# Attention and expert kernel: ScalarE's exponentials of step n moved ahead of its eviction of step n-2

### What is the reference?

```python
x  = h                                    # 4 x 512 x 128, float32
xn = layernorm(x)
q, k, v = xn @ Wq, xn @ Wk, xn @ Wv       # 16 heads of 64
probs = softmax(q . k * 0.125)            # per batch and head, 512 x 512
s  = layer_norm(xn + (probs . v) @ Wo) * gamma + beta
y  = sum over the top 2 of 8 experts: w * down(silu(gate(xn)) * up(xn))   # inner size 352
out = x + s * silu(y)
```

### Which lines change?

In each of the 31 units after the first, ScalarE's queue has the exponentials of the unit's first step, `exps(n)`, ahead of its eviction of tr0 for the unit before, `copy_probsT(n - 2)`; before they stood the other way round. No other queue and no instruction changes. In unit 0 there is no such eviction.

```diff
                 if u + 1 < UNITS:
                     q_high(u + 1)
                     k_high(u + 1)
+                exps(n)
                 if u >= 1:
                     copy_probsT(n - 2)
-                exps(n)
                 if u + 2 < UNITS and u != 3:
                     copy_v(u + 2, first_bank(u))
                 if u >= 1:
                     copy_probsT(n - 1)
```

### Where does the old version spend its time?

One profiled execution on the slowest core, in us unless ns is written; L12 is line 12 of the kernel. 1 busy time (PEld: TensorE's weight loads), 2 busy tenths in 40 slices (PEclk: granted clock), 3 DMA queues, 4 the chain that ended last, 5 costly groups with the idle time before them and its releaser, 6 DMA issues.

```text
span 651.8 us, 10768 instructions
## 1 busy us (share of the span) xinstructions
PE 579.0 (89%) x3288; PEld 417.9 (64%) x3288; DVE 418.3 (64%) x815; ACT 372.1 (57%) x866; POOL 276.7 (42%) x369
## 2 busy tenths in 40 slices
PE   3369989999997799999999999789599999999993
PEld 2347757777675466667667766466576667777661
DVE  4474988677655233333367896879488657797653
ACT  2365757777766133333277765457367766777650
POOL 5033236666666000000056776853836443444430
PEclk9698999999999699999999998979799999999998
DMA  6854467955444111111145553344434444565500
GB/s 214 205 137 99 98 186 197 236 145 146 122 114 121 42 49 50 50 54 51 31 106 132 147 136 79 83 118 117 106 95 108 107 98 97 122 143 125 114 0 17
DMA packets 51862, 71.64 MB, mean 110 GB/s; under 512 B 8928, under 2 KB 24288, under 8 KB 51680
## 3 DMA queue, kind: packets, MB, share of 16 engines
q1 hardware_dynamic: 49056, 64.13, 39.7%
q0 software_dynamic: 2752, 6.82, 3.7%
HBM read 12.26 MB, written 8.32 MB: 32 GB/s over the span
## 4 chain that ended last, share of the span: by engine, by line
PE 69%; DVE 9%; POOL 7%; issue 7%; ACT 3%; DMA 2%; SPq 1%; POOLq 0%; DVEq 0%; ACTq 0%
PE tr L914 13%; PE misc L925 13%; PE score L955 9%; PE score L899 8%; PE score L900 7%; PE tr L975 4%; PE misc L935 3%; DVE exp_bias L669 3%; POOL probs L333 3%; PE misc L963 2%; PE misc L856 2%; PE misc L858 2%; PE misc L857 2%; ACT probs L440 2%; POOL up_w L354 2%
## 5 line engine op out<-in xcount | busy, mean ns | idle before, releaser
L333 POOL TENSOR_SCALAR probs<-probs,inv_sum 128x512 f32<-128x512 f32 x256 | 174.9, 694 | 295.1 <-DVE inv_sum L676 294.9
L669 DVE TENSOR_REDUCE exp_bias<-score 128x2 f32<-128x1024 f32 x128 | 155.8, 1217 | 64.2 <-PE score L900 64.2
L440 ACT ACTIVATE probs<-score,exp_bias 128x512 f32<-128x512 f32 x256 | 173.5, 686 | 28.6 <-DVE exp_bias L669 26.1
L914 PE MATMUL tr<-ident,probs 128*128 128x128 f32 x1024 | 141.1, 281 | 15.6 <-POOL probs L333 15.5
L914 PEld LDWEIGHTS tr<-ident,probs 128*128 128x128 f32 x1024 | 121.1, 145 | 31.2 <-POOL probs L333 20.4
L899 PE MATMUL score<-k_hi_stack,q_stack 128*128 128x512 f32 x256 | 115.0, 449 | 11.9 <-DMA k_lo_stack<-k_lo 10.3
L925 PE MATMUL misc<-probsT,v 128*64 128x512 f32 x512 | 117.0, 599 | 0.9 <-DVE probsT L686 0.9
L900 PE MATMUL score<-k_lo_stack,q_stack 128*128 128x512 f32 x256 | 103.3, 404 | 0.0
L686 DVE COPY probsT<-tr 128x512 f32<-128x512 f32 x128 | 87.3, 682 | 22.9 <-PE tr L914 22.3
L452 ACT ACTIVATE probsT<-tr 128x512 f32<-128x512 f32 x128 | 76.5, 597 | 38.8 <-PE tr L914 38.6
L899 PEld LDWEIGHTS score<-k_hi_stack,q_stack 128*128 128x128 f32 x256 | 49.7, 194 | 42.2 <-issue 25.3
(11 more groups left out here) (134 smaller groups left out, 740.1 us busy)
## 6 DMA issues: line engine op xcount, KB each, us to landing
k_hi_stack<-k_hi SPq DMA_DIRECT2D x128, 128.0 KB
k_lo_stack<-k_lo SPq DMA_DIRECT2D x128, 128.0 KB
q_stack<-q_hi SPq DMA_DIRECT2D x64, 128.0 KB
q_stack<-q_lo SPq DMA_DIRECT2D x64, 128.0 KB
sorted_rows<-rows POOLq DMA_DIRECT2D x4, 640.0 KB, 8.7
rows<-sorted_rows SPq DMA_DIRECT2D x39, 64.0 KB, 1.9
results<-probsT SPq DMA_DIRECT2D x39, 64.0 KB, 1.5
wqkv<-gate_up_in SPq DMA_DIRECT2D x1, 1408.0 KB, 6.8
```

Of the source, the lines that this page charges most:

```text
L333: nc.gpsimd.tensor_scalar(probs[:, kind, it, :], probs[:, kind, it, :], inv_sum[:, kind, it:it + 1], 1.0, ALU.mult, ALU.mult)\
L440: nc.scalar.activation(probs[:, kind, it, :], score[:, it, :], ACT.Exp, bias=exp_bias[:, kind, it:it + 1], accum_out=exp_sum[:, kind, it:i ...
L669: nc.vector.tensor_reduce(exp_bias[:, kind, its], score[:, its, :], AX_X, ALU.max, negate=True)\
L914: last = nc.tensor.transpose(tr[j][:, jt * P:(jt + 1) * P], probs[:, kind, it, jt * P:(jt + 1) * P], ident[:])
```

### What were the times without the change?

| | |
|---|---|
| median of 3 runs | 653.86 us (653.73 to 653.98) |
| profiled execution | 653.86 us, span 651.8 us |
| granted TensorE clock, mean | 0.961 |
| PE busy | 579.0 us (89%) |
| DVE busy | 418.3 us (64%) |
| ACT busy | 372.1 us (57%) |
| POOL busy | 276.7 us (42%) |
| chain that ended last | PE 69%, DVE 9%, POOL 7%, issue 7%, ACT 3% |

### Faster or slower?

New time over old: 1.0124, so slower.

The changed kernel takes 662.64 us (median of 4 runs, 661.56 to 663.17); the kernel before took 653.92 us in the same comparison. By these medians it is slower by 8.7 us. The estimated ratio is 1.0124 (95% interval 1.0098 to 1.0149), a little under the ratio of the medians and worth 8.1 us; one of the four runs before took 656.12 us. The direction was forecast, the size was not: 658.2 us was predicted, with 661.5 us as the upper end.

What follows compares the result with a forecast made beforehand. The prediction took TensorE to bound the kernel where the change acts. It summed 653.9 + 6.0 lost in saturated units - 1.5 given back at gaps = 658.4 us, and stated 658.2 us, range 655.3 to 661.5, chance of slower 0.85.

Steps and rivals of the forecast that it cites:

- TensorE pays for every wait in its queue: Before and after the expert stage TensorE is busy through whole units of about 14 us; added waits are paid in full.
- ScalarE's timetable: In a saturated unit, exponentials start at 539.80 and 540.47, the tr0 eviction at 541.13 instead of 539.80, ending near 541.73.
- The wait in a unit, taken as 0.25 us: At the next transposes into tr0, TensorE starts 0.15 to 0.35 us late in a saturated unit; 0.25 taken.
- The strongest case for a faster kernel in the forecast: Bubble under 0.05 us a unit, earlier exponentials shorten every unit between 327 and 500 us: 651.5 us; chance of faster 0.07.
- Which units lose, and how much, taken as 24 alike: About 24 of the 31 touched units are saturated and lose 0.25 us each: 6.0 us lost.
- What comes back, taken as 1.5 us: Where TensorE has gaps, between 327 and 500 us, earlier exponentials give back 0.47 us at three or four places.
- The sum: Whole kernel: 653.9 + 6.0 - 1.5 = 658.4 us, with 658.2 us then predicted.

### Why the direction was right and the size was wrong

**The main cause.** The change makes ScalarE's eviction of a transpose bank (tr0) end too late for the weight load of TensorE's next transposes into the same bank, in nearly every unit, and TensorE is the engine without slack. The eviction is late because two exponentials now stand ahead of it in ScalarE's queue. A saturated unit takes 14.30 instead of 14.00 us. With the eviction put between the two exponentials, the first of them still early, the unit took 14.00 us again and the kernel 655.9 us, against 654.95 us for the unchanged kernel run beside it. With the eviction moved 1.14 us later still, the unit took 1.15 us more and the kernel 692.5 us. The rival cause is that exponentials at another time cost by themselves, through the other engines. It would have given 14.15 us in the first case and 14.30 us still in the second.

**TensorE pays for every wait in its queue: right.** The prediction read this from units in which TensorE was busy for all of 14.00 us, and the slope of 1.15 us for 1.14 us of lateness bears it out.

**ScalarE's timetable: right.** The eviction was forecast 1.33 us later than before; measured from the start of the k copy it moved from +0.50 to +1.82 us, 1.32 us.

**The wait in a unit, taken as 0.25 us: a little small.** It measured 0.30 us: 0.10 us of idle array, and 0.20 us because the weights are no longer loaded early and the transposes no longer begin while the last projection matmul ends. This split is read from two timelines and was not tried by itself. The eviction ended 0.04 us before TensorE had worked off its queue, so who compares only those two moments finds no loss. The weight load is what must be in time. The strongest case for a faster kernel in the forecast was that the eviction lands within what TensorE has queued and so costs under 0.05 us a unit; it did land there, and the unit lost 0.30 us all the same. The Trainium skill, "TensorE: Matmul & The Clock Gate", section "Architectural detail: the array is 16× 32×32, not 1× 128×128", says that TensorE's queue can pull a weight load ahead of matmuls in flight. The traces agree: the load began 0.26 us before TensorE was free in the kernel before, and 0.07 us after in the changed one.

**Which units lose, and how much, taken as 24 alike: this is the step that failed.** The prediction put one price, 0.25 us, on 24 units, a gain on three or four, and nothing on the three or four that are left of the 31. Twenty periods grew by about 0.30 us, 6.0 us together, just what 24 times 0.25 had given; that the two agree is in part luck, too many units at too low a price. But three other periods grew by 1.6 us together (0.63, 0.61 and 0.40 us), and the last two units by 1.4 us. Where there is no q, k or v projection left to do, TensorE has nothing with which to hide a late eviction. And where the row maxima come late, the eviction now waits for them, since it stands behind the exponentials: in the last unit TensorE stood for 1.58 us on it. The new order in the last two units alone made them 1.43 us longer in the trace, and the kernel took 656.41 us against 654.95 us. The periods of 0.63 and 0.61 us more are those in which VectorE does the routing. That late maxima are the cause there is read from the chain of waits and was not tried by itself; that the order is the cause is shown, as with the eviction between the exponentials they grew by only 0.25 and 0.18 us.

**What comes back, taken as 1.5 us: near.** The periods with gaps gave back 1.1 us. With the new order in three units with gaps only, the sum of their periods was 66.74 us, against 67.61 to 67.75 us in three traces with the old order there. The step was right in kind and somewhat large.

**The sum.** The forecast added 6.0 and took off 1.5, which is +4.5 us and 658.4 us; 658.2 us was then stated. The two traces show +6.0, +1.6, +1.4 and -1.1 us, which is +7.9 us. With the 0.25 us of the period with the expert stage, which varies by more than that from run to run, it is 8.2 us.

**The rest.** The other 1.3 us of the spans' difference arise in the first 49 us, ahead of anything the change touches. The granted clock was 1.00 from 40 to 48 us before, and 0.53 and 0.61 in the two halves after, much of it at 1.2 rather than 2.4 GHz. With the change in the last two units alone the same 1.3 us appeared there too. Executions of the unchanged kernel beside it lay between 652.94 and 656.47 us with clocks from 0.951 to 0.962. Three of the four runs of before in the first comparison lay at 653.7 to 654.0 us, so up to about 1 us of the 8.7 us measured there may be this. It does not bring the change into the predicted sum: 7.9 us is well over the 4.5 us of that sum.

### What carries over to other kernels?

When a queue is reordered, compute for each moved item that TensorE waits for when TensorE's weight load would start, not when its array runs dry; here 0.04 us to spare still cost 0.30 us. Then list the units that lack part of the usual work (the last ones, those with extra work on another engine) and price them one by one, since an item put behind a waiting one inherits its wait. If a wait is hidden by moving other work ahead of it, follow what the moved item itself releases: four score matmuls put ahead of the transposes removed one wait of 0.30 us and made another, and the unit took 14.50 us.

### What did the runs show of the hardware?

The time of the first 70 us varies from run to run, and the granted clock with it: with the same order of work up to there, q copy 3 came 0.9, 1.3 and 3.9 us later in three other traces than in that of the kernel before. From 18 to 66 us the granted clock was 0.75, 0.75 and 0.72 in the three, and 0.86 in the kernel before. The ratios of whole kernels scatter accordingly, with intervals of 0.15 to 0.25% to each side, while the period of a saturated unit repeats within 0.02 us (13.98 to 14.00). A step of 1 us in the middle of this kernel is read from periods and not from the total.

A weight load that waits for ScalarE's eviction starts 0.11 to 0.12 us behind its end (548.25 to 548.36 and 572.99 to 573.11).
